# Attention and feed-forward on eight cores: query blocks in alternating pairs, one earliest/latest list for the filling groups, all steps in pairs

### Which function is being tuned?

```python
# x: (16, 2048, 1024) float32, 16 heads of 64, weights 1024 x 1024
def _L0_attn_ref(x, Wk, Wq, Wv, Wu, bu):
    keys = x @ jnp.triu(Wk).T
    queries = x @ jnp.tril(Wq).T
    values = x @ Wv.T
    # reshaped to (b, t, h, s)
    dot = jnp.einsum('bqhs,bkhs->bhqk', queries, keys) * scale
    att = jax.nn.softmax(dot, axis=-1)
    out = jnp.einsum('bhqk,bkhs->bqhs', att, values).reshape(b, t, e)
    return out @ Wu.T + bu
def _L0_ffn_ref(x, weight, disha):
    result = jnp.einsum('bsd,od->bso', x, weight)
    pooled = x.reshape(*x.shape[:-1], x.shape[-1] // r, r).sum(axis=-2)
    return result + pooled @ disha
x = x + _layernorm(_L0_attn_ref(_layernorm(x), Wk, Wq, Wv, Wu, bu))
x = x + _layernorm(_L0_ffn_ref(_layernorm(x), weight, disha))
```

### Which lines change?

Units of a sequence now alternate between windows 0 and 1 (in the second sequence with window 0 ahead by up to four head pairs), and windows 2 and 3 follow, so that a new head pair of K and V is needed every second unit. The layout of the filling window by window is replaced by one pass over all steps: every group has a step from which it is ready and a step by which it is wanted; in each step the ready group with the earliest wanted step is laid until that step's budget of TensorE time (0.48 to 0.72 us) is spent. All steps are issued in pairs. The attention output gets one DRAM buffer per window and sequence in place of two, and the loads of the second sequence's transposed input are waited for by quarters.

```diff
+TB = 9
+PACE0, PACE1, PACE2 = 25, 34, 22
...
-        for n in range(NG // 8 - 1):
-            if n % 2 or 8 * n >= NGL:
-                self.due.append((8 * n + 10, [("A", n)]))
-        for tc in range(NTC):
-            self.due.append((self.ln_step(tc) + 12, [("L", tc, 0), ("L", tc, 1)]))
-        self.due.sort()
+        self.units = [(0, w, fc) for fc in range(NFC) for w in range(2)]
+        first = [(w, fc) for k in range(4) for w, fc in ((0, 2 * k), (0, 2 * k + 1), (1, k))]
+        self.units += [(1, w, fc) for w, fc in first + [(1, fc) for fc in range(4, NFC)]]
+        for b in range(NB):
+            at = 16 + 32 * b
+            self.units[at:at] = [(b, w, fc) for w in (2, 3) for fc in range(NFC)]
+        self.pos = {g: u for u, g in enumerate(self.units)}
...
-        for b in range(NB):
-            for w in range(NW):
-                self.window(b, w)
+        self.schedule()
...
-    def lay(self, groups, s0, s1):
...
+    def cost(g):
+        return {"V": 0.12, "X": 0.06, "L": 0.06, "A": 0.06}.get(g[0], 0.216)
...
-        return NFC * NST * (1 + tc // 7) + 4 + 18 * (tc % 7)
...
-        if w == 0:
-            late = [y[0], y[1] + x[0], f[0], y[2] + x[1], f[1], y[3] + x[2], f[2] + x[3],
-                    [("gap", 2)] + f[3]]
...
+        return 24 + 14 * tc
+    @staticmethod
+    def turn_step(tc):
+        return NUN // 2 * NST - 124 + 4 * tc
+    def lists(self):
+        q = [(0, w, fc) for fc in range(1, NFC) for w in range(2)]
+        q += [(0, w, fc) for w in (2, 3) for fc in range(NFC)]
+        q += [(1, w, fc) for fc in range(NFC) for w in range(2)]
+        q += [(1, w, fc) for w in (2, 3) for fc in range(NFC)]
+        want = {"Q": [], "K": [], "V": [], "Y": [], "A": [], "X": [], "F": [], "L": []}
+        for b, w, fc in q:
+            u = self.pos[(b, w, fc)]
+            late = NST * u - 12
+            if b == 0 and w == 3:
+                late = min(late, NST * (self.pos[(0, 3, 0)] - 1) + 2 * fc)
+            want["Q"].append((late, ("Q", b, w, fc)))
+        for i in range(len(want["Q"]) - 2, -1, -1):
+            late, g = want["Q"][i]
+            want["Q"][i] = (min(late, want["Q"][i + 1][0] - 6), g)
+        for b in range(NB):
             for fc in range(NFC):
+                if b or fc:
+                    want["K"] += [(NST * self.pos[(b, 0, fc)] - 12, ("K", b, fc, i))
+                                  for i in range(4)]
+            for p in range(4):
+                if b or p:
+                    want["V"] += [(NST * self.pos[(b, 0, 2 * p)] - 22 + i, ("V", b, p, i))
+                                  for i in range(8)]
+        for n in range(NIT - 2):
+            late = (NUN // 4 * NST + 24 + PACE0 * n if n < TB else
+                    NUN // 2 * NST + 10 + PACE1 * (n - TB) if n < NTC else
+                    NUN // 2 * NST + 202 + PACE2 * (n - NTC))
+            for k in "YXF":
+                want[k] += [(late, (k, n, h)) for h in range(2)]
+        for n in range(NG // 8 - 1):
+            if n % 2 or 8 * n >= NGL:
+                want["A"].append((8 * n, ("A", n)))
+        for tc in range(NTC):
+            want["L"] += [(self.ln_step(tc) + 20, ("L", tc, h)) for h in range(2)]
+        return want
+    def ready(self, g):
+        end = self.done.get
+        k = g[0]
+        if k == "K":
+            _, b, fc, i = g
+            t = end(("K", b, fc - 2, 3), -9) + 8 if fc > 1 else end(("K", b - 1, fc + 6, 3), -9) + 8
+            if b:
+                t = max(t, NST * (self.pos[(0, 3, fc)] + 1) + 1, self.turn_step(4 * i + 3) + 8)
+            return t
+        if k == "V":
+            _, b, p, i = g
+            t = end(("V", b, p - 2, 7), -9) + 10 if p > 1 else end(("V", b - 1, p + 2, 7), -9) + 10
+            if b:
+                t = max(t, NST * (self.pos[(0, 3, 2 * p + 1)] + 1) + 3,
+                        self.turn_step(2 * i + 1) + 8)
+            return t
+        if k == "Q":
+            _, b, w, fc = g
+            t = NST * (self.pos[(b, w, fc)] - QR + 1) + 2
+            i = self.wq_order.index((b, 0 if w == 1 else w, fc))
+            if i > 1:
+                pb, pw, pf = self.wq_order[i - 2]
+                t = max(t, end(("Q", pb, 1 if pw == 0 else pw, pf), -9) + 8)
+            if b and w < 2 and fc == 0:
+                t = max(t, self.turn_step(4 * w + 3) + 8)
+            return t
+        if k == "A":
+            return 8 * g[1] + 10
+        if k == "L":
+            return self.ln_step(g[1]) + 10
+        _, n, h = g
+        if h:
+            return end((k, n, 0))
+        if k == "Y":
+            b, w = n // NTC, n // 4 % 4
+            if n >= NIT - 4:
+                t = NGL + NFC * NST // 2 + 16
+            else:
+                t = NST * (self.pos[(b, w, NFC - 1)] + 1) + 14
+            if n:
+                t = max(t, end(("Y", n - 1, 1), 9999) + 6)
+            if n > 1:
+                t = max(t, end(("F", n - 2, 1), 9999) + 9, end(("Y", n - 2, 1)) + 7)
+            return t
+        if k == "X":
+            return end(("Y", n, 1), 9999) + 11
+        return max(end(("X", n, 1), 9999) + 3, end(("F", n - 1, 1), 9999 if n else -9) + 6)
+    @staticmethod
+    def budget(s):
+        return (0.6 if s < 64 else 0.5 if s < NUN // 4 * NST else 0.56 if s < NUN // 2 * NST else
+                0.72 if s < NUN // 2 * NST + 192 else 0.48 if s < NGL else 0.7)
+    def schedule(self):
+        self.wq_order = [(b, w, fc) for b in range(NB) for w in (0, 2, 3) for fc in range(NFC)]
+        want = self.lists()
+        now, left, spare, bank = None, 0.0, 0.0, [-9, -9]
+        part = 0
+        for s in range(3, NG):
+            left = min(left, 0.0) + self.budget(s)
+            if s % 2:
+                left += min(spare, 0.3)
+            while left > 0:
+                if now is None:
+                    some = [v[0] for v in want.values() if v and self.ready(v[0][1]) <= s]
+                    if not some or 2 * (bank[-2] // 2 + 1) > s:
+                        break
+                    now, part = min(some)[1], 0
+                    want[now[0]].pop(0)
+                    self.enter(now)
+                    self.fill[s].append((now, 0, 0))
+                elif not self.fill[s] or self.fill[s][-1][0] != now:
+                    self.fill[s].append((now, part, part))
+                part += 1
+                left -= self.cost(now)
+                self.fill[s][-1] = (now, self.fill[s][-1][1], part)
+                if part == self.parts(now):
+                    bank = [bank[-1], s]
+                    self.done[now] = s
+                    now = None
+            spare = max(left, 0.0)
+        assert now is None and not any(want.values()), (now, want)
...
-                if u % NFC == NFC - 1 and not (8 * g[1] >= NGL and sub):
-                    n = u // NFC * 4 + (2 * sub if 8 * g[1] >= NGL else 0)
-                    put(s + 3 if s < NG else s, ("ao", n))
-                    put(s + 3 if s < NG else s, ("ao", n + 1))
+                b, w, fc = self.units[u]
+                if fc == NFC - 1 and not (8 * g[1] >= NGL and sub):
+                    n = (b * NW + w) * 4
+                    for i in range(2 if 8 * g[1] >= NGL else 4):
+                        stored.add(("ob", n + i))
...
+            if 112 <= s < 120:
+                chain.append(("weff", s - 112))
...
-            if wi == 3 and k % 5 == 0 and k // 5 < NTC:
-                put(s + 8, ("lt", k // 5))
+            if s in [self.turn_step(tc) for tc in range(NTC)]:
+                put(s, ("lt", [self.turn_step(tc) for tc in range(NTC)].index(s)))
...
-            room = min(room, 0.5) + (1.5 if k < 112 and wi % NW == 0 else 1.1 if s >= NGL else 1.0)
+            room = min(room, 0.5) + 1.05
...
-    o_d = nc.dram_tensor("o_b", [2, D, 512], BF16).ap()
+    o_d = nc.dram_tensor("o_b", [NB * NW, D, 512], BF16).ap()
...
-                    done = 64 * (wi + 1) if wi < NB * NW - 1 else 64 * (wi + 1 + t // 2)
-                    e.wait_ge(st_ob[0], done)
-                    e.wait_ge(st_ob[1], done)
+                    k = tt.pos[(wi // NW, wi % NW, NFC - 1)]
+                    if n >= NIT - 4:
+                        k = NUN - 1
+                    e.wait_ge(st_ob[0], 16 * (k // 2 + 1))
+                    e.wait_ge(st_ob[1], 16 * ((k + 1) // 2))
                     e.dma_start(aot[n % 2][:].rearrange("p (ec q) -> p ec q", ec=NDC),
-                                o_d[wi % 2].rearrange("(ec p) q -> p ec q", p=128)
+                                o_d[wi].rearrange("(ec p) q -> p ec q", p=128)
                                 [:, :, t * 128:(t + 1) * 128]).then_inc(ld_ao[n % 2], 16)
...
-                    if fc == 0 and wi >= 2:
-                        e.wait_ge(f_mm, tt.at[("Y", (wi - 2) * 4 + 3, 1)] + 1)
-                    e.dma_start(o_d[wi % 2, fc * 128:(fc + 1) * 128, q0 * 128:(q0 + nq) * 128],
+                    e.dma_start(o_d[wi, fc * 128:(fc + 1) * 128, q0 * 128:(q0 + nq) * 128],
...
```

(74 more changed lines are left out.)

### What does the profiler show before the change?

One profiled execution on the slowest core, in us unless ns is written; L12 is line 12 of the kernel. 1 busy time (PEld: TensorE's weight loads), 2 busy tenths in 40 slices (PEclk: granted clock), 3 DMA queues, 4 the chain that ended last, 5 costly groups with the idle time before them and its releaser, 6 DMA issues.

```text
span 1380.3 us, 42458 instructions; the slowest of 8 cores (1373.5 to 1380.3 us)
## 1 busy us (share of the span) xinstructions
PE 1233.7 (89%) x15680; PEld 663.2 (48%) x15680; DVE 762.0 (55%) x1547; ACT 1038.3 (75%) x1075; POOL 122.5 (9%) x237
## 2 busy tenths in 40 slices
PE   3899998999989999999999888889998999999974
PEld 2556664444444444444665555444444444444431
DVE  5533434577657765765355555346553665376655
ACT  5666669888888989986645555788988988988740
POOL 2211100010101000000000000000000100000000
PEclk9999999999999999999999998899999999999986
DMA  7635413332242315431312101131213121311110
GB/s 206 128 59 87 76 24 80 87 99 79 81 119 75 107 52 161 98 82 42 81 23 37 44 18 37 38 74 45 64 30 79 27 59 36 92 53 52 56 68 31
DMA packets 86644, 96.13 MB, mean 70 GB/s; under 512 B 53424, under 2 KB 67760, under 8 KB 86448
## 3 DMA queue, kind: packets, MB, share of 16 engines
q1 hardware_dynamic: 73776, 75.58, 18.1%
q0 software_dynamic: 12672, 17.83, 9.3%
HBM read 82.38 MB, written 28.84 MB: 81 GB/s over the span
## 4 chain that ended last, share of the span: by engine, by line
PE 65%; DVE 11%; ACT 9%; issue 8%; DMA 5%; POOL 1%; DVEq 1%; ACTq 0%; POOLq 0%; SPq 0%
PE psO L549 17%; PE psS L520 16%; ACT pt L739 8%; PE psF L633 8%; PE psF L601 8%; PE psF L642 7%; PE psF L589 4%; PE psF L578 4%; DMA yt<-x 1%; DMA o_b<-obt 1%; DVE lnx L817 1%; DMA aot<-o_b 1%; DMA out<-xt 1%; DVE ft L835 1%; DVE yt L829 1%
## 5 line engine op out<-in xcount | busy, mean ns | idle before, releaser
L739 ACT ACTIVATE pt<-psS 128x1024 bf16<-128x1024 f32 x1024 | 1000.3, 1032 | 274.5 <-PE psS L523 244.3
L520 PE MATMUL psS<-qf,kfm 64*128 64x256 bf16 x2048 | 384.3, 275 | 36.6 <-ACT pt L739 32.9
L549 PE MATMUL psO<-vp,pt 128*128 128x65 bf16 x8192 | 415.3, 196 | 1.2 <-DVE vp L794 0.6
L549 PEld LDWEIGHTS psO<-vp,pt 128*128 128x128 bf16 x8192 | 306.4, 98 | 192.6 <-issue 192.4
L523 PE MATMUL psS<-qf,kfm 64*128 64x256 bf16 x2048 | 386.9, 276 | 0.0
L520 PEld LDWEIGHTS psS<-qf,kfm 64*128 64x128 bf16 x2048 | 124.1, 94 | 308.5 <-issue 288.9
L633 PE MATMUL psF<-wut,aot 128*128 128x512 bf16 x480 | 140.5, 386 | 17.8 <-DMA aot<-o_b 11.5
L642 PE MATMUL psF<-wft,lnx 128*128 128x512 bf16 x480 | 138.7, 382 | 3.5 <-DVE lnx L817 3.3
L601 PE MATMUL psF<-wvb,lnxt 128*128 128x256 bf16 x1024 | 122.1, 273 | 0.0
L523 PEld LDWEIGHTS psS<-qf,kfm 64*128 64x128 bf16 x2048 | 120.6, 94 | 0.0
L601 PEld LDWEIGHTS psF<-wvb,lnxt 128*128 128x128 bf16 x1024 | 96.5, 98 | 13.0 <-issue 0.2
(11 more groups left out here) (83 smaller groups left out, 884.4 us busy)
## 6 DMA issues: line engine op xcount, KB each, us to landing
xt<-x SPq DMA_DIRECT2D x60, 512.0 KB, 4.0
out<-xt SPq DMA_DIRECT2D x32, 512.0 KB, 2.7
aot<-o_b SPq DMA_DIRECT2D x30, 256.0 KB, 3.4
o_b<-obt SPq DMA_DIRECT2D x56, 128.0 KB, 2.5
wvb<-wv POOLq DMA_DIRECT2D x8, 512.0 KB, 5.8
ln_b<-lnt SPq DMA_DIRECT2D x16, 256.0 KB, 2.1
lnxt<-ln_b SPq DMA_DIRECT2D x16, 256.0 KB, 4.8
yt<-x SPq DMA_DIRECT2D x4, 512.0 KB, 8.7
```

The lines of the kernel that those rows point to most:

```text
L520: e.matmul(ps[:, i * 256:(i + 1) * 256], kfm[0:64, k0:k0 + 128], qf[0:64, q0:q0 + 256], start=(i == 0), stop=True, tile_position=(0, 0), s ...
L549: m = e.matmul(ps[:, c0:c0 + 65], p[:, h * 512 + i * 256 + qb * 128: h * 512 + i * 256 + (qb + 1) * 128], vp[:, v0:v0 + 65], start=(kc == ...
L739: e.activation(pt[s % 4][:, :], psS[s % 2][:, :], AF.Exp, scale=SCALE).then_inc(p_exp, 1)
```

### How fast was the old version?

| what | before |
|---|---|
| time, median of 3 runs | 1384.92 us (1384.6 to 1385.91) |
| the profiled execution: its own time / its span on the slowest core | 1381.87 us / 1380.3 us |
| TensorE matmul busy | 1233.7 us, 89% |
| ScalarE busy | 1038.3 us, 75% |
| exp: count, mean of one; first and last start | 1024, 1032 ns; 45.3 and 1331.6 us |
| exps that started before 60 us | 3 |
| one filling matmul of 512 columns by itself, mean | 379 to 396 ns |
| VectorE busy | 762.0 us, 55% |
| granted TensorE clock, mean, on the 8 cores | 0.973 to 0.978 |
| matmuls of filling with 512 columns (Y, F, Q, K) | 480, 480, 288, 288 |
| V matmuls of 256 columns | 1024 |
| mean rate over the span of all DMA | 70 GB/s |

### What happened to the run time?

The kernel now needs 5.1% less time.

| | before | after |
|---|---|---|
| time, median | 1385.41 us | 1314.05 us (1313.58 to 1317.10) |
| ratio, 95% interval | | 0.9488 (0.9475 to 0.9501) |
| profiled execution, span of the slowest core | 1380.3 us | 1315.6 us |
| granted TensorE clock, mean, 8 cores | 0.973 to 0.978 | 0.985 to 0.991 |
| from the values of step 0 to those of step 1022 | 1265.3 us | 1200.5 us |

The kernel is 5.1% faster, 71 us, where 123 us were forecast, and the time lies above the range. The two profiled executions lie 65 us apart, and all of that is in the steps (65 us, worked out from the starts in the timelines); start and end changed by 6 us each in opposite ways. Some executions run slower, with a lower granted clock on one die; all times here are of the others.

The account below looks back on a forecast made before the run. The prediction took TensorE (1054 us) and the exps (1057 us) together to set the pace. Start 60, steps 1149, end 49 and 4.6 us between span and time gave about 1262 us, range 1228 to 1305 us.

Parts of the forecast that it names:

- the two causes named: In the attention steps: fewer switches between scores, values and filling, some 77 us of TensorE, and filling spread evenly instead of in lumps.
- TensorE's sum: Over all steps: 1024 times 0.58 us plus 460 us of evenly spread filling, 1054 us of TensorE work.
- the crowded windows: First windows, crowded with K, Q and V, at 1.31 us a step, in the second sequence 1.86 us, while ScalarE idles.
- 1.3 us a step: The 192 steps with a filling budget of 0.72 us: each was forecast to be 1.3 us long.
- The rival that late evictions would keep every pair at 1.31 us a step: All steps: late evictions and loads under the tighter order give 1337 us of steps, 1451 us in all; chance of slower 0.05.
- pairs free 77 us of TensorE: On 768 steps: a step takes 0.58 us in a pair against 0.68 us alone, without filling, freeing some 77 us.
- 1.125 us a step on average: Average pace taken for 1021 steps of the changed kernel, 1149 us in all.
- the other terms: Outside the steps: start 60 us, end 49 us behind the last exp, 4.6 us between span and time, all kept unchanged.
- two sums: Over all steps: TensorE's evenly spread work, 1054 us, set level with the exps' 1057 us.
- exps at 1032 ns: ScalarE's exps in the steps: 1024 times 1032 ns, 1057 us needed by the exps alone.
- 60 us at the start and 49 us behind the last exp: Before steps run steadily and after the last exp: both times were forecast to stay as before.

### Why was the prediction wrong?

**The direction was right, and of the two causes named the even filling; the size was not.** Forecast were 1262 us (1228 to 1305); 1314 us were measured, from 1385 us before. The main cause of the gain is the even filling, that is the matmuls outside the attention steps laid evenly between them. With unit order, pairs and matmuls left as changed, but the filling bunched by a budget of 0.8 us a step, the kernel took 1386.7 us, level with before. With the even filling and single steps it took 1347.3 us, 38 us less than before; pairs on top gave 33 us more. That the alternating windows allow the evenness is shown only in part: with window-by-window order the same list needs 1.6 to 2.2 us of filling a step in the first windows and the kernel took 1409.9 us, but some of that are waits on VectorE that this placement brought (46 us in 11 waits), and no other placement was tried.

**How evenness pays was seen only in part.** The forecast spoke of TensorE's sum. Within the steps, TensorE's waits before filling matmuls (for evictions, norms and loads) fell from 57 to 24 us, and the time that it lost by a lower granted clock by up to 19 us. The hand-off of the scores described below, with the switches that the pairs save, accounts for some 15 us by an estimate that steps through the planned filling. The three come to about the 65 us won in the steps, but they overlap, and no run separates them.

**The forecast counted the crowded windows rightly.** It had them at 1.31 and 1.86 us a step, with ScalarE idle, and expected them to shrink. Exps in the stretch from 780 to 860 us went from 43 to 63. Where the list's budget is 0.72 us the forecast said 1.3 us a step: the changed kernel shows 1.26 to 1.32 us from step 512 to 704. The rival that late evictions would keep every pair at 1.31 us a step did not come: the other stretches of 64 steps took 1.03 to 1.22 us a step.

**The step that failed: pairs free 77 us of TensorE.** The switches were read rightly (0.68 us for a single step without filling, 0.58 for one of a pair), but freed TensorE time was taken for time won. The kernel before with all steps in pairs took 1400.5 us, 15 us more than before; the changed kernel with single steps took 1347.3 us, so pairs are worth 33 us on top of the even filling and less than nothing without it. The missing time is in a wait: there are two score buffers, so the second scores of a pair can't start before the second exp of the pair before is done. Summed over all pairs the changed kernel loses about 115 us between first and second scores, and TensorE's listed waits for exps rose from 32.9 to 71.7 us. The Trainium skill, page "TensorEngine Tiling (Array Packing)", section "Key Properties", says that changing the tiling mode drains TensorE. That agrees with the 0.10 us a step between single steps and pairs; by that rule fewer changes are cheaper, which is true of TensorE alone.

**The second step that failed: 1.125 us a step on average.** It was 1.175 us (1200.5 us over 1022 steps), and 0.05 us on 1021 steps is the whole error of 52 us, as the other terms cancel. The forecast compared two sums, 1054 us of TensorE and 1057 us of exps, and added some slack by guess. Both engines work in a loop, and what counts is each pair and the one ahead of it. A light pair behind a heavy one takes 2.42 us however little filling it has, since its scores came late, the first of its exps starts 0.55 us after them and the two follow each other at 0.92 us; light pairs in a row take 1.84 us. So a heavy pair's delay isn't made up by the next light one. Stepped through the planned filling, this gives an estimate of 1171 us for the steps, against about 1100 us for the greater of 1.84 to 1.86 us and TensorE's need, pair by pair; measured were 1200.5. With exps of half the width pairs with 0.8 to 1.0 us of filling fell from 2.42 to 2.02 us, which is what TensorE needs, and the time fell by 65 us to 1248.7 us (one run). That shows the hand-off. The stepping had given 108 us for this run; in place of the rest other waits came up, as TensorE's waits before filling matmuls rose from 24 to 53 us.

**A number read wrongly: exps at 1032 ns.** That is the length of one; back to back they start 0.92 us apart (four in 3.84 us with one at 1.02 us; light pairs take 1.84 us for two). The exps' own floor is 1024 x 0.92, about 940 us, not 1057 us. The Trainium skill, page "ScalarE: Activation LUTs", section "Step-by-step: what each stage is for", gives 0.833 ns an element; by that 1024 columns would take 853 ns, an estimate that lies under the 0.92 us of the trace. The error hid itself, as the hand-off raised the real pace above both.

**A term that was missing: the clock and a late load.** Before, TensorE waited four times for the load of the attention output, 11.5 us in all, and after such a wait the granted clock fell to 0.50, its lower level of 1.2 GHz. TensorE in the kernel before (length, busy (count), granted clock, DMA share, GB/s):

```profile
1052.00:1054.00 2.00, 1.67 (x28) 1.00 0.76 273
1054.00:1056.00 2.00, 0.45 (x10) 0.88 0.14 43
1056.00:1058.00 2.00, 0.00 (x0) 0.50 0.83 190
1058.00:1060.00 2.00, 1.77 (x12) 0.50 0.29 66
1060.00:1062.00 2.00, 2.00 (x20) 0.50 0.00 0
1062.00:1064.00 2.00, 2.00 (x26) 0.91 0.00 0
```

It was idle for some 3.8 us, did the 4 us behind at half clock and then had the full clock again. The Trainium skill, page "TensorE: Matmul & The Clock Gate", section "What's actually happening", says that the slow clock is the default and activity releases it; these rows agree. The list lays the output projection 14 steps or more behind the last unit of its window and each window has a buffer of its own, and this wait is gone from the kernel after. Three of the eight falls of the clock within the steps of the kernel before followed such a load; the others followed waits of TensorE for VectorE, as of 1.4 us twice near 826 us. Over the steps, stretches of 6 us times one minus their granted clock sum to 22 us before and 3.4 us after. At most these 19 us of the 71 came over the clock, since not all the work at half clock held up the end; how much exactly stays open. The late load and the clock worked for the change, so this missing term doesn't explain why the gain came out smaller.

**Start and end.** The forecast kept 60 us at the start and 49 us behind the last exp. Values of step 0 began 6 us later (72.3 against 66.5 us), and the end behind the last step became 6 us shorter; they cancel.

### What carries over to other kernels?

Where two engines hand buffers to each other with only two of them, don't compare their sums of work: step through the loop item by item with the measured start-to-start pitch and the hand-off, because a heavy item delays the light one behind it and the light one can't give the time back. Spread side work evenly before batching it to save switches, and change the order of the main work if deadlines stand in the way of evenness. A switch saved is worth its full time only on an engine that waits for nothing else. And count what side work waits for: bunched, it also runs ahead of the engines that feed it and take its results.

### What did the runs show of the hardware?

Exps of 128x1024 from PSUM last 1.02 us, but start 0.92 us apart when back to back; with 512 columns 0.60 us and about 0.5 us (two in 1.09 us). An exp started about 0.55 us after the first of its scores' matmuls had started.

With all eight cores in this load the mean granted clock was 0.985 to 0.991 and full (2.4 GHz) in nearly all stretches between stalls; it fell to 0.50 after TensorE had stood idle for some us, as after the 3.8 us at 1054 us in the kernel before, and the bunched kernel had twice the loss of the even one (38 against 18 us).
